# Attention values of a head group issued as one run of four key tiles, with twelve probability tiles instead of eight

**Trace summary.** How to read it: one execution, slowest core, us unless ns; L and a number is a source line. 1 busy time by engine, 2 the same in 40 slices (tenths; PEclk the granted TensorE clock), 3 DMA queues, 4 the chain that set the end, 5 groups by cost and what they waited for, 6 DMA issues and landing times. The chain is left out here.

```text
span 412.2 us, 7536 instructions; the slowest of 8 cores (407.9 to 412.2 us)
## 1 busy us (share of the span) xinstructions
PE 368.0 (89%) x2828; PEld 299.5 (73%) x2828; DVE 264.1 (64%) x612; ACT 216.8 (53%) x464; POOL 149.5 (36%) x239
## 2 busy tenths in 40 slices
PE   8598999999899999899987999999999877888776
PEld 6596768988777666699985776765889766545566
DVE  0934287747987675276549978754475539997452
ACT  4275253521566667645432756667554129878152
POOL 1796264100267008360020393029150108655010
PEclk9989999999999999999989999999999998999999
DMA  7997049933352000000606441000002364000000
GB/s 200 323 340 247 2 108 214 190 99 92 108 206 78 2 2 2 0 2 2 153 14 159 136 135 47 0 5 2 6 0 65 91 183 149 2 0 2 2 1 25
DMA packets 13272, 34.98 MB, mean 85 GB/s; under 512 B 1754, under 2 KB 9243, under 8 KB 11180
## 3 DMA queue, kind: packets, MB, share of 16 engines
q1 hardware_dynamic: 13236, 34.51, 29.3%
HBM read 26.70 MB, written 0.28 MB: 65 GB/s over the span
## 5 line engine op out<-in xcount | busy, mean ns | idle before, releaser
L1166 ACT ACTIVATE probsT<-ps 128x512 f32<-128x512 f32 x128 | 73.4, 600 | 38.8 <-PE ps L833 36.0
L489 POOL TENSOR_TENSOR rstd<-veps,neg_half 128x2 f32<-128x2 f32 x15 | 10.5, 700 | 162.8 <-DVE veps L1384 138.3
L833 PE MATMUL ps<-q_ring,k_ring 128*128 128x256 f32 x256 | 55.5, 301 | 3.0 <-ACT probsT L1166 1.8
L833 PEld LDWEIGHTS ps<-q_ring,k_ring 128*128 128x128 f32 x256 | 42.0, 189 | 15.6 <-ACT probsT L1166 8.6
L1512 DVE TENSOR_REDUCE neg_max<-ps 128x1 f32<-128x512 f32 x64 | 42.0, 685 | 15.4 <-PE ps L785 15.4
L519 POOL TENSOR_TENSOR w_lo<-w,w_hi 128x256 fp32r<-128x256 f32 x64 | 47.5, 771 | 0.0
L1223 ACT ACTIVATE hid_hi<-ps,vec 128x256 fp32r<-128x256 f32 x56 | 26.6, 474 | 35.5 <-PE ps L1007 35.4
L1502 DVE TENSOR_REDUCE neg_part<-ps 128x2 f32<-128x512 f32 x64 | 39.7, 681 | 3.0 <-PE ps L777 3.0
L640 PE MATMUL ps<-ones 128*128 128x128 f32 x256 | 37.9, 300 | 2.9 <-DVE msq L1693 1.3
L640 PEld LDWEIGHTS ps<-ones 128*128 128x128 f32 x256 | 35.2, 214 | 4.2 <-DVE msq L1693 1.3
L1110 ACT ACTIVATE h_hi<-hf 128x256 fp32r<-128x256 f32 x30 | 12.5, 417 | 46.5 <-DVE hf L1404 45.9
(11 more groups left out here) (161 smaller groups left out, 876.0 us busy)
## 6 DMA issues: line engine op xcount, KB each, us to landing
w<-in_w SPq DMA_DIRECT2D x8, 1024.0 KB, 6.6
q_ring<-stage SPq DMA_DIRECT2D x15, 256.0 KB, 4.1
ada_rest<-in_ada_w SPq DMA_DIRECT2D x1, 3584.0 KB, 27.6
w_qkv<-in_wqkv SPq DMA_DIRECT2D x4, 768.0 KB, 6.4
k_ring<-stage SPq DMA_DIRECT2D x12, 256.0 KB, 3.7
q_ring<-zeros_ones SPq DMA_DIRECT2D x5, 512.0 KB, 8.3
k_ring<-zeros_ones SPq DMA_DIRECT2D x5, 512.0 KB, 18.7
w_o<-in_wo SPq DMA_DIRECT2D x3, 512.0 KB, 3.3
```

Of the source, the lines that this page charges most:

```text
L833: last = mm(ps[:, TS[u % 2], NC * j:NC * (j + 1)], k_ring[:, k_head(l, i), P * kt:P * (kt + 1)], q_ring[:, c, i, :], start=True, stop=True)
L1166: A(probsT[:, prob_tile(u), :], ps[:, TS[u % 2], :], ACT.Exp).then_inc(S["exp_done"], 1)
```

**Old kernel.**

| what | value |
|---|---|
| median of 3 runs | 414.62 us (413.96 to 425.55) |
| the profiled execution, its own time | 413.97 us |
| its span on the slowest core | 412.2 us |
| spans of the eight cores | 407.9 to 412.2 us |
| granted TensorE clock of the cores | 0.988 to 1.0 |
| PE busy | 368.0 us (89%) |
| DVE, ACT, POOL busy | 264.1 (64%), 216.8 (53%), 149.5 us (36%) |
| L1166, exponential 128x512, ACT | x128, 73.4 us, 600 ns each |
| L1512, row maximum 128x512, DVE | x64, 42.0 us, 685 ns each |
| L833, scores, PE | x256, 55.5 us, 301 ns each |
| L846, values, PE | x512, 34.3 us |

**Reference program.**

```python
# blocks 1 and 2 (block 1 shares each key/value head among four query heads; block 2 scales and biases q, k, v)
h = _ln(x) * (1.0 + sc1) + sh1
scores = jnp.einsum('bhqd,bhkd->bhqk', q, k) * D ** (-0.5)
attn = jax.nn.softmax(scores, axis=-1)
out = jnp.einsum('bhqk,bhkd->bqhd', attn, v).reshape(b, n, c)
x = x + gate1 * (out @ w_proj)
x = x + gate2 * (gelu((_ln(x) * (1.0 + sc2) + sh2) @ w1 + b1) @ w2 + b2)
```

**Patch.** The values of a group are issued at every eighth step, all four key tiles in one run, at the step at which the second run of two came before. `probsT` has twelve tiles and a place rule modulo twelve; it now covers `stage` (eight tiles) and the 8 KB behind it, in which lie four KB that only block 3 uses and `hid_hi`, a ring of the MLP. The wait for the second chunk's q load moves from unit 4 to unit 8, where the tiles over q in `stage` are first written. The exponential waits for values from unit 12 on instead of unit 8.

```diff
-PT = 8
+PT = 12
+STAGE_TILES = 8
 def with_values(s):
-    return (s - LEAD - LAGV) % 4 == 3
+    return (s - LEAD - LAGV) % GU == GU - 1
         def prob_tile(u):
-            return (u + PT // 2) % PT
+            return (u + STAGE_TILES // 2) % PT
...
-                if u == PT // 2:
+                if u == PT - STAGE_TILES // 2:
                     pe.wait_ge(q_loaded[1], 48 * l)
...
                     if u >= 0 and with_values(s):
-                        values(l, u // GU, u % GU // 2 - 1)
-                        values(l, u // GU, u % GU // 2)
+                        for kt in range(NT):
+                            values(l, u // GU, kt)
```

**Effect.** The kernel now needs 2.8% more time.

The changed kernel takes 425.19 us (median of 4 runs, 425.10 to 426.82) against 414.29 us for the kernel before: a ratio of 1.0277, 95% interval 1.0243 to 1.0311. Slower, by 11 us. In some executions of the kernels here two or more cores of one die show a lower granted clock and take some per cent longer: ratios leave such executions out, and readings leave out such cores (cores 2 and 3 of the kernel with filled waits). The profiled execution took 426.82 us. The spans of its cores are 418.8 to 425.0 us, mean 420.7; before they were 407.9 to 412.2, mean 410.1.

The account below looks back on a forecast made before the run. TensorE was taken as nearly the bound in attention of blocks 1 and 2. Sixteen merges at 0.33 us save 5.3 us, new waits cost 3.2 us, about 2.1 us net: 412.4 us, range 409.5 to 415.4.

Parts of the forecast that it names:

- its 2.1 us: Whole kernel: net saving forecast, 5.3 us saved by 16 merges less 3.2 us of new waits.
- TensorE bounds the attention of blocks 1 and 2: Where the change acts: TensorE has nearly no gap, 58.52 of 60 us busy, though it isn't quite bound alone.
- The window: The 60 us stretch of the timeline read for busy times: TensorE 58.52, VectorE 42.74, ScalarE 40.98 us.
- The wait of 0.31 us: After a run of values: scores already wait 0.31 us for an exponential, so TensorE isn't quite bound alone.
- Joining two runs saves 0.33 us: Each merge in blocks 1 and 2: entering about 0.18 us plus leaving 0.15 us saved, 5.3 us over 16.
- New waits of 0.2 us a period: Scores behind exponentials, spread behind the reciprocal copy: 0.2 us per period of 8.04 us, 3.2 us in all.
- the sum: Blocks 1 and 2: 5.3 us saved by merges less 3.2 us of new waits, about 2.1 us gained.
- The way to the slower side: Longer run starves ScalarE and VectorE: waits 0.5 us a period, 417.3 us; slower by over 2% given 0.03.
- The 0.69 us of the copy: Before the spread of the reciprocals: the copy it waits for, read as 0.69 us, met once the run is removed.
- The tiles and the moved waits cost nothing: Twelve tiles: the wait for exponentials or q loads they relax wasn't seen to bind; the MLP's ring is free by then.

**Why the prediction was wrong.**

It said 412.4 us, within 409.5 to 415.4; the kernel takes 425.2, 2.8% slower. (414.62 less its 2.1 us is 412.5.)

**Main cause, shown by runs.** Joining the values of a group takes the earlier run of two key tiles, 1.0 us of work that was ready by then, out of the place where TensorE would otherwise wait for the reciprocals or for ScalarE's exponentials. TensorE issues its matmuls in the order of the program, so it now waits there, 1.29 us where it waited for nothing and 1.07 us where it waited 0.23 (a core at full clock), and does the moved work later on top. From the matmuls that VectorE needs for the reciprocals to those that need the reciprocals it takes 2.50 us with the run inside, and 2.62 us without it. With the twelve tiles kept and the two runs in their old places the kernel ran at 1.0019 of the time before; with two short runs but the first one step ahead of the second, and not four, at 1.0223, so a long unbroken run isn't needed for the loss. How much of the late waits is the two runs' crowding stays open.

**TensorE bounds the attention of blocks 1 and 2.** Right where it was looked at, wrong as a statement on all of it. The window had TensorE busy for 58.52 of 60 us. By groups the kernel before shows full busy time up to group 5, and then 6.66 of 6.98 and 6.22 of 6.50 us, with ScalarE busy 5.65 of those 6.50. In the late groups ScalarE is almost as loaded, and the run lay beside its longest stretch of work. The late groups lost most: 1.1, 1.3 and 0.8 us a block between groups 5 and 8. The wait of 0.31 us that the prediction took for TensorE's was that of a weight load, with matmuls still running.

**Joining two runs saves 0.33 us.** The gross saving is about there, 0.24 to 0.31 us: a run of two key tiles holds TensorE 1.00 us until the next matmul and the joined one 1.87, so leaving costs 0.13 us less, and the entry before a run, 0.33 to 0.40 us after the last pair began where a pair holds 0.22, is saved once. But nowhere did it shorten the distance from group to group. In the quietest groups, 3 to 5, that went from 8.05 to 8.08 us: TensorE comes to the turn of the maxima, which waits for VectorE's product with the reciprocals, 1.45 us behind the spread where it was 1.19 (core 1, block 2, group 3).

**New waits of 0.2 us a period, from one group to the next.** This is the step that failed. It named the right waits, the spread behind the reciprocal copy and the scores behind the exponentials, but put one small number on all sixteen periods. At full clock the distances between groups grew by 1.05, 0.52, 0.03, 0.04, 0.86, 1.02 and 0.12 us, net of what was saved (one long copy on one core makes 0.2 of the second): a mean of 0.52 us, where the sum had 0.13 us less a period. With the saving added back that is about 0.8 us of waits, an estimate, and not 0.2. The prediction saw that the removed run stood ahead of the spread and didn't follow it: VectorE, after idling 1.51 us through the long run (0.65 before), has a joining of maxima and a reduction of 0.68 us ahead of the reciprocals, and only then comes the copy. The copy alone was taken as the wait.

**The way to the slower side.** It was given 0.5 us a period and 417.3 us, for starved engines. The direction was right and the price a quarter of the loss (2.7 of 10.9 us), with a chance of 0.03 on over 2% slower.

**The clock was not in the sum.** The gaps let TensorE's granted clock fall: 0.63 and 0.67 over two late stretches of 4 us, and 14 of 128 runs of values at 2.3 to 3.6 us where they last 1.93. The distances with these falls sum to 55.88 us a block and those without to 54.68, so they cost about 2.4 us on average, an estimate. The Trainium skill, "TensorE: Matmul & The Clock Gate", Part 1, has the clock at 1.2 GHz for an idle and at 2.4 GHz for a busy TensorE; the trace agrees on the two levels, with the joined run up to 1.9 times as long. With the late waits filled by unused matmuls no run of values was slow on the six cores that were read, and the distances from group 5 to 8 summed to 20.84 us, against 21.43 with the falls; they would be 20.25 at full clock without the filling, which itself lengthened the distance from 6 to 7 from 7.52 to 8.21. The kernel's time stayed the same within its interval (1.0262 and 1.0277). What the clock alone costs is read from the trace, not isolated by a run.

**The copy beside GpSimd.** The 0.69 us of the copy was read as its length. It is 0.29 us away from GpSimd's operations, up to 2.61 us beside them in the changed kernel, and 0.42 us always when it reads PSUM. The Trainium skill, "SBUF — State Buffer", section "SBUF: two separate sides", has some of VectorE's instructions share a port pair with GpSimd's, held by one of them for a whole instruction while the other blocks. The trace agrees for the usual 0.42 to 0.77 us, a delay shorter than one of GpSimd's operations of 0.7 us, but the copy of 2.61 us lost 2.3 us, more than three of them, and ended 0.15 us behind the last of the row. It isn't the main cause: with the copy fed from PSUM the changed kernel still took 1.0258 of the time before, against 1.0277. It is a part of the early loss: the first two distances fell by 0.75 us a block then, of the 1.6 us that the join had added, and the steady 0.42 us took some of it back in the groups in which GpSimd is idle.

**The tiles and the moved waits cost nothing.** Right within what the runs can tell: 1.0019 with them alone, interval 0.9968 to 1.007.

**Where the loss lies.** Joined in the first four groups of a block alone the kernel took 1.0122 of the time before, in the last four alone 1.0183. Of the 10.6 us by which the mean span of the cores grew, 9.7 are the distances between groups in blocks 1 and 2 and 0.5 the start and the end of the two attentions, as means over the cores; the rest was not traced.

**What to carry to other kernels.**

On an engine that works in order, independent work between a producer and its late consumer is a buffer: before moving such a piece, list for each place it leaves what the next instruction waits for and when that would be ready, in each stage by itself. Saving a switch of 0.3 us isn't worth a 1 us piece that covers a latency. A busy share of 98% over a long window doesn't say that work can be moved for nothing: it can be that high because the work stands where it does.

**What the runs showed of the hardware.**

- A copy of 128x256 fp32 on VectorE from SBUF took 0.29 us alone, mostly 0.42 to 0.77 us beside GpSimd's row of 0.7 us operations (0.85 us at times), and 1.2 to 3.3 us on a few occasions, in the kernels with two runs as well. The same copy with its source in PSUM took 0.42 us in all 16 cases of a core. The steady form gave no clearly better time here: 424.0 to 424.8 us, against 425.1 and more.
- A wait of 0.9 to 1.2 us, on top of smaller ones in an otherwise busy stretch, was followed by a granted clock of one half on some cores and not on others of the same execution. With unused matmuls laid into the waits every run of values on the six cores that were read went at the full clock.
- The run of values with four 32-column tiles side by side went at 0.43 us a key tile (the next matmul began 1.87 us after a run of four and 1.00 us after a run of two), and ending a run twice and not once cost 0.13 us (twice 1.00 less 1.87).
